# Set-up loads in the order of need, and the first block normalised beside the modulation

**Profiler page.** How to read it: one execution, slowest core, us unless ns; L and a number is a source line. 1 busy time by engine, 2 the same in 40 slices (tenths; PEclk the granted TensorE clock), 3 DMA queues, 4 the chain that set the end, 5 groups by cost and what they waited for, 6 DMA issues and landing times. The chain is left out here.

```text
span 5438.2 us, 91238 instructions
## 1 busy us (share of the span) xinstructions
PE 4896.2 (90%) x30925; PEld 1903.8 (35%) x31496; DVE 5065.5 (93%) x10206; ACT 4290.9 (79%) x3386; POOL 3554.3 (65%) x4831
## 2 busy tenths in 40 slices
PE   3888888999999999999999999999999999999954
PEld 1222223333333333333333333333333333344333
DVE  3999999999999999999999999999999999999921
ACT  1888888888888888888888888888888888888821
POOL 1566666656677666876677666776577766777543
PEclk7999999999999999999999999999999999999978
DMA  5442221344343334444334443333434433454236
GB/s 147 112 119 34 30 32 55 82 94 90 80 103 88 78 83 91 103 99 83 80 80 101 100 85 77 91 91 82 94 87 101 96 79 79 92 130 104 71 131 200
DMA packets 500531, 495.98 MB, mean 91 GB/s; under 512 B 38112, under 2 KB 411232, under 8 KB 500064
## 3 DMA queue, kind: packets, MB, share of 16 engines
q1 hardware_dynamic: 462784, 424.55, 35.0%
q0 software_dynamic: 12288, 33.57, 2.0%
q10 hardware_dynamic: 24992, 31.99, 1.8%
HBM read 363.09 MB, written 126.89 MB: 90 GB/s over the span
## 5 line engine op out<-in xcount | busy, mean ns | idle before, releaser
L868 DVE TENSOR_SCALAR_CACHE_REDUCE E<-S 128x1024 f32<-128x1024 f32 x4096 | 4795.2, 1216 | 120.9 <-PE S L716 110.2
L775 ACT ACTIVATE E<-E,row_min 128x4096 f32<-128x4096 f32 x1024 | 3799.8, 3711 | 834.9 <-DVE row_min L875 831.0
L716 PE MATMUL S<-qT,kT 128*128 128x512 bf16 x7621 | 2267.3, 383 | 295.0 <-DVE E L868 191.2
L727 PE MATMUL R<-E,wsum 128*32 128x512 f32 (+1 forms) x16384 | 1980.2, 555 | 57.2 <-POOL wsum L1092 55.7
L1088 POOL TENSOR_TENSOR rz<-zsum,minus_one 128x1 f32<-128x1 f32 x1024 | 565.3, 552 | 1305.6 <-ACT E L775 1288.0
L716 PEld LDWEIGHTS S<-qT,kT 128*128 128x128 bf16 x8192 | 594.4, 98 | 2111.2 <-DVE E L868 1518.0
L1108 POOL TENSOR_TENSOR pool_sum<-pool_sum,E 128x1024 f32<-128x1024 f32 x448 | 1076.1, 2402 | 37.4
L727 PEld LDWEIGHTS R<-E,wsum 128*32 128x32 f32 x16384 | 322.7, 108 | 932.9 <-issue 834.1
L1106 POOL TENSOR_SCALAR E<-E,rz 128x1024 f32<-128x1024 f32 x448 | 500.6, 1117 | 0.3
L679 PEld LDWEIGHTS M<-xT,w1s 128*128 128x128 f32 x2576 | 339.0, 193 | 57.5 <-issue 11.6
L690 PE MATMUL M<-w2s,hid 128*128 128x256 f32 x1288 | 334.2, 382 | 11.3 <-ACT hT L781 11.3
(11 more groups left out here) (205 smaller groups left out, 2646.7 us busy)
## 6 DMA issues: line engine op xcount, KB each, us to landing
w1s<-in_L_ffn_W SPq DMA_DIRECT2D x161, 512.0 KB
w2s<-in_L_ffn_W SPq DMA_DIRECT2D x161, 512.0 KB, 4.4
sorted_dram<-hid SPq DMA_DIRECT2D x12, 2816.0 KB, 24.3
qT<-q_dram SPq DMA_DIRECT2D x256, 128.0 KB, 6.4
kT<-k_dram SPq DMA_DIRECT2D x256, 128.0 KB, 7.1
E<-in_L_ffn_W SPq DMA_DIRECT2D x46, 512.0 KB, 4.5
bias_s<-bias_dram SPq DMA_DIRECT2D x161, 130.0 KB
xs<-sorted_dram SPq DMA_DIRECT2D x161, 128.0 KB
```

The source lines that it names most:

```text
L716: last = pe.matmul(S[n % 3][:, h, :], kT[b % 2][:, tile_cols(tile)], qT[b % 2][:, q0:q0 + 512], start=True, stop=True)
L727: last = pe.matmul(R[32 * q:32 * q + 32, h, :], wsum[T % 3][:, DH * (1 - e):DH * (3 - e)], heads[:, q, e, h, :], start=(tile == 0 and e == ...
L775: nc.scalar.activation(E[T % RING][:, :], E[T % RING][:, :], ACT.Exp, bias=row_min[T % 3][:, :], scale=-1.0, accum_out=zsum[T % 3][:, :]). ...
L868: dve.tensor_scalar(E[T % RING][:, ch * CHUNK:(ch + 1) * CHUNK].rearrange("p (h n) -> p h n", h=2), S[n % 3][:, :, :], -1.0, None, ALU.mul ...
```

**Old kernel.**

| | before |
|---|---|
| median of 3 runs | 5450.32 us (5445.09 to 5452.38) |
| profiled execution: time, span | 5439.95 us, 5438.2 us |
| busy, share of the span | VectorE 93%, TensorE 90%, ScalarE 79%, GpSimd 65% |
| first function of ScalarE starts | 24.98 us |
| modulation products, TensorE | 26.52 to 39.68 us |
| VectorE's derived rows end | 57.59 us |
| first score product | 108.62 us |

**Computes.**

```python
mod = (_silu(c) @ wmod).reshape(c.shape[0], 6, 1, -1)      # c: 2 x 256, wmod: 256 x 1536
sa, ca, ga, sb, cb, gb = (mod[:, 0], ..., mod[:, 5])
ga = (2 * (ga >= 0) - 1) * jnp.maximum(jnp.abs(ga), 0.25)  # gb the same
h = _layernorm(x) * (1 + ca) + sa
x = x + ga * attention(h, Wq, bq, Wk, bk, Wv, bv, Wo, bo)
h = _layernorm(x) * (1 + cb) + sb
x = x + gb * mixture_of_experts(h, Wg, bg, W1, b1, W2, b2, gamma, beta)   # top 2 of 8
```

**Modification.** The loads get six semaphores by their use. SyncE issues x's first block, then c, the first 512 columns of wmod, Wq, Wk, Wv and their biases, the other 1024 columns of wmod, and the expert biases. Wo, Wg, bo, gamma, beta and bg go to ScalarE's queue. TensorE forms the first 512 columns (sa and ca) of both batches, then the rest of batch 0, then the first block's turn, Q and K, then the rest of batch 1, then V. VectorE takes sa and 1 + ca of batch 0 and the scaled bq first (`first_rows`), on which ScalarE's Q and GpSimd's normalisation now wait; the other rows follow when all of the modulation is there. ScalarE rounds Q and K before it takes V. TensorE and GpSimd still wait for `rows_ready` ahead of the loop.

```diff
@@ sync engine @@
-            cload(wmod_s, wmod.rearrange("(k p) n -> p k n", p=P))
             for b in range(NB):
                 for k in range(2):
-                    cload(cT[:, k, b:b + 1], c[b:b + 1, k * P:(k + 1) * P].rearrange("b p -> p b"))
-            for dst, src in ((wq_s[:, :, :], Wq), (wk_s[:, :, :], Wk), (wv_s[:, :, :], Wv), (wo_s, Wo), (wg_s[:, :, :], Wg)):
-                cload(dst, src.rearrange("(k p) n -> p k n", p=P))
-            for dst, src, n in ((bo_r, bo, D), (gamma_r, gamma, D), (beta_r, beta, D), (bg_r[:, :], bg, NE)):
-                cload(dst, src.rearrange("(a n) -> a n", a=1).to_broadcast([P, n]))
+                    sp.dma_start(cT[:, k, b:b + 1], c[b:b + 1, k * P:(k + 1) * P].rearrange("b p -> p b"), allow_slow_non_contiguous=True).then_inc(c_in, 16)
+            sp.dma_start(wmod_s[:, :, 0:2 * D], by_rows(wmod)[:, :, 0:2 * D]).then_inc(mod_first_in, 16)
+            for dst, src in ((wq_s, Wq), (wk_s, Wk), (wv_s, Wv)):
+                sp.dma_start(dst[:, :, :], by_rows(src)).then_inc(proj_in, 16)
             for dst, src in ((bq_c, bq), (bk_c, bk), (bv_c, bv)):
-                cload(dst[:, :], src.rearrange("(k p) -> p k", p=P))
+                sp.dma_start(dst[:, :], src.rearrange("(k p) -> p k", p=P), allow_slow_non_contiguous=True).then_inc(proj_in, 16)
+            sp.dma_start(wmod_s[:, :, 2 * D:6 * D], by_rows(wmod)[:, :, 2 * D:6 * D]).then_inc(mod_rest_in, 16)
...
-            sp.wait_ge(consts_in, 16 * CONST_LOADS)
+            sp.wait_ge(expert_bias_in, 16 * 2 * NE)
@@ tensor engine @@
+            def modulation(b, n):
+
+                at = 3 * b + n
+                for k in range(2):
+                    pe.matmul(S[at // 2][:, at % 2, :], cwide[:, k, b, :], wmod_s[:, k, n * 512:(n + 1) * 512], start=(k == 0), stop=(k == 1)).then_inc(mod_ready, 1)
+
             pe.wait_ge(c_silu, 1)
...
-            last.then_inc(mod_ready, 1)
+            pe.wait_ge(mod_first_in, 16)
+            modulation(0, 0)
+            modulation(1, 0)
+            pe.wait_ge(mod_rest_in, 16)
+            modulation(0, 1)
+            modulation(0, 2)
             pe.wait_ge(consts_ready, 1)
-            for kind in PRE_PIECES:
+            pe.wait_ge(proj_in, 16 * 6)
+            for kind in ("h1T", "Q", "K"):
                 for part in range(2):
                     piece(kind, 0, part)
+            modulation(1, 1)
+            modulation(1, 2)
+            for part in range(2):
+                piece("V", 0, part)
             pe.wait_ge(rows_ready, 1)
@@ scalar engine @@
-            act.wait_ge(consts_in, 16 * CONST_LOADS)
+            act.dma_start(wo_s, Wo.rearrange("(k p) n -> p k n", p=P)).then_inc(rest_in, 16)
+            act.dma_start(wg_s[:, :, :], Wg.rearrange("(k p) n -> p k n", p=P)).then_inc(rest_in, 16)
+            for dst, src, n in ((bo_r, bo, D), (gamma_r, gamma, D), (beta_r, beta, D), (bg_r[:, :], bg, NE)):
+                act.dma_start(dst, src.rearrange("(a n) -> a n", a=1).to_broadcast([P, n])).then_inc(rest_in, 16)
+            act.wait_ge(c_in, 16 * 2 * NB)
             nc.scalar.activation(csig, cT, ACT.Exp, scale=-1.0).then_inc(c_exp, 1)
-            act.wait_ge(rows_ready, 1)
-            for kind in PRE_PIECES:
-                take(kind, 0)
+            take("h1T", 0)
+            act.wait_ge(first_rows, 1)
+            take("Q", 0)
+            take("K", 0)
             round_part(0, HI)
             round_part(0, MID)
+            take("V", 0)
@@ vector engine @@
-            dve.wait_ge(mod_ready, 1)
+            dve.wait_ge(mod_ready, 2)
+            dve.tensor_copy(sa_r[:, 0, :], S[0][:, 0, 0:D])
+            dve.tensor_scalar(c1a_r[:, 0, :], S[0][:, 0, D:2 * D], 1.0, None, ALU.add)
+            dve.wait_ge(proj_in, 16 * 6)
+            dve.tensor_scalar(bq_c[:, :], bq_c[:, :], 1.0 / D, None, ALU.mult).then_inc(first_rows, 1)
+            dve.wait_ge(mod_ready, 2 * 3 * NB)
+            dve.wait_ge(rest_in, 16 * 6)
...
-            dve.tensor_scalar(bq_c[:, :], bq_c[:, :], 1.0 / D, None, ALU.mult).then_inc(rows_ready, 1)
+            dve.sem_inc(rows_ready, 1)
@@ gpsimd engine @@
             inverse_deviation("one", 0)
-            pool.wait_ge(rows_ready, 1)
+            pool.wait_ge(first_rows, 1)
             normalise("one", xin, xin, rows_of_batch(c1a_r, 0), rows_of_batch(sa_r, 0), 0)
             take_off_high(0)
             low_parts(0)
+            pool.wait_ge(rows_ready, 1)
```

More of the change, by code:

```diff
@@ L347, in adaln_layer @@
         wo_s = E[4][:, 2560:2560 + 2 * D].rearrange("p (k n) -> p k n", k=2)
-        consts_in, bias_staged, zeros_ready, zero_filled = sem("consts_in"), sem("bias_staged"), sem("zeros_ready"), sem("zero_filled")
+        c_in, mod_first_in, mod_rest_in, proj_in = sem("c_in"), sem("mod_first_in"), sem("mod_rest_in"), sem("proj_in")
+        rest_in, expert_bias_in, first_rows = sem("rest_in"), sem("expert_bias_in"), sem("first_rows")
+        bias_staged, zeros_ready, zero_filled = sem("bias_staged"), sem("zeros_ready"), sem("zero_filled")
         x_in, x1_in = sem("x_in"), sem("x1_in")
@@ L426, in _, with by_rows @@
         def _(sp):
[L427 to L431, removed]
+            def by_rows(src):
+                return src.rearrange("(k p) n -> p k n", p=P)
             sp.dma_start(xin[:, :, :], x_blocks[0]).then_inc(x_in, 16)
-            cload(wmod_s, wmod.rearrange("(k p) n -> p k n", p=P))
             for b in range(NB):
                 for k in range(2):
-                    cload(cT[:, k, b:b + 1], c[b:b + 1, k * P:(k + 1) * P].rearrange("b p -> p b"))
-            for dst, src in ((wq_s[:, :, :], Wq), (wk_s[:, :, :], Wk), (wv_s[:, :, :], Wv), (wo_s, Wo), (wg_s[:, :, :], Wg)):
-                cload(dst, src.rearrange("(k p) n -> p k n", p=P))
-            for dst, src, n in ((bo_r, bo, D), (gamma_r, gamma, D), (beta_r, beta, D), (bg_r[:, :], bg, NE)):
-                cload(dst, src.rearrange("(a n) -> a n", a=1).to_broadcast([P, n]))
+                    sp.dma_start(cT[:, k, b:b + 1], c[b:b + 1, k * P:(k + 1) * P].rearrange("b p -> p b"), allow_slow_non_contiguous=True).then_inc(c_in, 16)
+            sp.dma_start(wmod_s[:, :, 0:2 * D], by_rows(wmod)[:, :, 0:2 * D]).then_inc(mod_first_in, 16)
+            for dst, src in ((wq_s, Wq), (wk_s, Wk), (wv_s, Wv)):
+                sp.dma_start(dst[:, :, :], by_rows(src)).then_inc(proj_in, 16)
             for dst, src in ((bq_c, bq), (bk_c, bk), (bv_c, bv)):
-                cload(dst[:, :], src.rearrange("(k p) -> p k", p=P))
+                sp.dma_start(dst[:, :], src.rearrange("(k p) -> p k", p=P), allow_slow_non_contiguous=True).then_inc(proj_in, 16)
+            sp.dma_start(wmod_s[:, :, 2 * D:6 * D], by_rows(wmod)[:, :, 2 * D:6 * D]).then_inc(mod_rest_in, 16)
             for e in range(NE):
-                cload(bias_stage[:, e, 0:NF], b1[e].rearrange("(f p) -> p f", p=P))
-                cload(bias_stage[:, e, NF:NF + D], b2[e:e + 1, :].to_broadcast([P, D]))
-            assert loads[0] == CONST_LOADS, loads
+                sp.dma_start(bias_stage[:, e, 0:NF], b1[e].rearrange("(f p) -> p f", p=P), allow_slow_non_contiguous=True).then_inc(expert_bias_in, 16)
+                sp.dma_start(bias_stage[:, e, NF:NF + D], b2[e:e + 1, :].to_broadcast([P, D])).then_inc(expert_bias_in, 16)
             def parts_out(b):
@@ L1011, in _ @@
                 part = [modr[b][:, n * D:(n + 1) * D] for n in range(6)]
-                dve.tensor_copy(sa_r[:, b, :], part[0])
-                dve.tensor_scalar(c1a_r[:, b, :], part[1], 1.0, None, ALU.add)
+                if b > 0:
+                    dve.tensor_copy(sa_r[:, b, :], part[0])
+                    dve.tensor_scalar(c1a_r[:, b, :], part[1], 1.0, None, ALU.add)
                 dve.tensor_copy(sb_r[:, b, :], part[3])
@@ L1354, in _ @@
             deviation_last(GROUP_SIZES[NG - 1] - 1)
-CONST_LOADS = 33
 _INS = ['L0_attn_X_embed', 'L0_attn_Wq', 'L0_attn_bq', 'L0_attn_Wk', 'L0_attn_bk', 'L0_attn_Wv', 'L0_attn_bv', 'L0_attn_Wo', 'L0_attn_bo', 'L0_ffn_Wg', 'L0_ffn_bg', 'L0_ffn_W1', 'L0_ffn_b1', 'L0_ffn_W2', 'L0_ffn_b2', 'L0_ffn_gamma', 'L0_ffn_beta', 'L0_c', 'L0_wmod']
```

**Predicted.** The loop, bound by VectorE's copies and TensorE's products, stays unchanged behind a serial set-up chain. To the block's turning 41, V 2.8, Q and K 2, less 1 allowed: 45 us off 5450.3 gives 5405 us, range 5395 to 5421.

**Effect.** The edit saved 0.75% of the run time.

| | before | after |
|---|---|---|
| median of 4 runs | 5449.78 us (5445.09 to 5452.38) | 5407.36 us (5407.15 to 5409.05) |
| ratio, 95% interval | | 0.9925 [0.9913, 0.9937] |
| profiled execution: time, span | 5439.95, 5438.2 us | 5407.25, 5405.5 us |
| first score product | 108.62 us | 64.87 us |

The kernel is faster by 42.4 us in the medians. The interval of the ratio, applied to 5449.78 us, gives 34 to 47 us. In the profiled pair the first score comes 43.75 us earlier; the spans differ by only 32.7. The profiled execution of the kernel before was 9.8 us under its median, the one after at its median, so the spans of this pair say less than the medians.

What follows compares the result with a forecast made beforehand.

Steps and rivals of the forecast that it cites:

- ScalarE's function at 7.5 us, 17.5 gained: Set-up start: ScalarE's first function waits for four early loads, not all 33, so starts at 7.5 instead of 24.98 us.
- Eight product records, 6 us, ahead of the first rows: First modulation products: only 8 of 24 records stand before the first block's rows, taking 6 us; done at 15, not 39.7.
- VectorE's 18 us of rows out of the chain, about 1 us left: Before the normalisation: three short VectorE operations, about 1 us, replace 18 us of row work; normalisation starts near 16.3.
- The rest of the modulation under the normalisation, if its 1 MB has landed by 17 us, and 1 us allowed: During the normalisation: TensorE's remaining modulation fits beneath it if its wmod data lands by 17; 1 us of loss allowed.
- V out of the chain between K and the rounding, 2.8: Between K's taking, over at 72.89, and the rounding at 75.70: V leaves the chain, gaining 2.8 us.
- Q and K faster by 1 to 3 us, 2 taken: Q and K products: TensorE comes to them with work just behind it and may run them 1 to 3 us faster.
- Store and reload of the split Q and K of equal length: End of set-up: store and reload of the split parts, up to the first score at 108.62, keep their length; no gain.
- The loop unchanged: Loop over the tiles: the change touches nothing in it, so it follows unchanged, shifted 45 us earlier.

Runs made afterwards that it cites:

- the run with the pause: The changed kernel with the rest of batch 0's modulation moved behind K, leaving TensorE without work during the normalisation; one run, 5408.86 us.

**Why the prediction was right, and where its steps were off.**

The main cause of the 42.4 us: work left the serial chain ahead of the first score product, which came at 64.87 us instead of 108.62. The largest piece is VectorE's row work: the first block's normalisation starts once VectorE has formed the three things that it and Q need, and no longer waits for all of the modulation (12 products, which the trace shows as 24 records) and 18 us of derived rows. The larger part is the order of the work, not the loads. With the new order alone, and the wait for all 33 loads left in, the first score came at 75.86 us and the kernel took 5415.57 us against 5448.12 for the kernel before in the same comparison; with the new loads alone it came at 102.07, and the kernel took 5442.67. The 43.75 us split so, by the starts in the two traces:

| step of the chain | before | after | gained |
|---|---|---|---|
| to ScalarE's first function | 24.98 | 12.39 | 12.59 |
| function to the normalisation | 32.72 | 6.63 | 26.09 |
| normalisation to Q's first product | 5.86 | 5.52 | 0.34 |
| Q's first product to K taken | 9.33 | 5.83 | 3.50 |
| K taken to the rounding | 2.81 | 0.09 | 2.72 |
| rounding to the first reload | 10.14 | 10.15 | -0.01 |
| reload to the first score | 22.78 | 24.26 | -1.48 |

The prediction said that the set-up is a serial chain for whose end the loop waits, and that the loop follows shifted: 45 us from the chain, 5405 us. The trace gives 43.75, the medians 42.4, the time 5407.4. Its steps:

- **ScalarE's function at 7.5 us, 17.5 gained: wrong, 12.39 and 12.59.** It assumed that c, now issued first, would land at least as fast as in the kernel before (5.7 us after issue). The last of the four loads took 9.6. With ScalarE's own six loads issued behind its function, c landed in 2.3 us at most and the function started at 4.84. So the loads that the change put on the second queue delayed c, and the first 512 columns of wmod with it (landed 10.9 us after issue with them, 3.6 without). The Trainium skill, in "DMA: Bandwidth & Descriptors", section "Queues, rings and completion order", says that each DMA engine goes round between the queues for which it has work; the trace agrees in that 512-byte loads wait longer beside a busy second queue (9.6 against 2.3 us). This term alone was 4.9 too large.
- **Eight product records, 6 us, ahead of the first rows: wrong, 3.8.** VectorE's first rows wait for only two products, those of batch 0, and each product is two records, so 4 of the 24; batch 1's stand behind. From 14.29 to 18.08 are 3.8 us. I read the order on TensorE and not the count that VectorE waits for. This gave back 2.2 us.
- **VectorE's 18 us of rows out of the chain, about 1 us left: right.** The three short operations and GpSimd's start took 0.94 us (18.08 to 19.02), and the rest of the rows ended at 50.91, before anything needed them.
- **The rest of the modulation under the normalisation, if its 1 MB has landed by 17 us, and 1 us allowed: the landing wrong, 19.45.** TensorE then worked without a gap up to the turn (its transposing of the normalised block) at 23.16; the normalised block had been ready since 22.82 (21.55 + 1.27). So this path, and not c, set the turn, by 0.34 us: with the 1 MB landing as it did, an earlier c could not have brought it forward. To the turn the prediction had 40 us (41 less 1), the trace has 38.47.
- **V out of the chain between K and the rounding, 2.8: right, 2.72.**
- **Q and K faster by 1 to 3 us, 2 taken: the mechanism right, the size too small, 3.50.** All of the products of Q and of K ran at the full clock (granted 1.00), where before they ran at half (0.50). When the rest of batch 0's modulation was taken out from under the normalisation, the granted clock was 0.50 again and that stretch took 9.41 us instead of 5.83. The Trainium skill's "TensorE: Matmul & The Clock Gate", section "Part 1: The HAM clock gate", has the two levels, 1.2 GHz when idle and 2.4 GHz when busy; the traces agree, 0.50 in the kernel before, where TensorE came from 21.95 us of idle time, and 1.00 in the changed one, where it came from work. The turn of the block gained from the same clock, which the prediction did not count: from its first product to Q's are 1.38 us instead of 1.93.
- **Store and reload of the split Q and K of equal length: the store right, the reload 1.48 us longer.** In the kernels that keep the old loads the reload took 22.78 and 23.10 us, in the four with the new loads 23.72 to 24.26. The cause stays open.
- **The loop unchanged: as far as can be measured.** 43.75 gained before the first score and 42.4 in the medians agree within an interval of 34 to 47. The kernel before alone spread over 16 us in 13 runs of one comparison (5439.79 to 5455.79), so a few us in the loop would not be seen.

Up to the turn the prediction was 1.5 us too high and in the reload 1.5, against 1.5 too low for Q and K and 0.5 for the turn. That the sum came within 1.3 us of the trace is in part luck, and so is the size of the first part: a function 4.9 us late cost little, because the shorter product term gave back 2.2 and the last part of wmod held the turn nearly as long anyway.

The run in which c landed early shows this. Its function started 7.55 us earlier, but bv and the last part of wmod, issued over 5 us earlier, landed only 1.0 and 0.4 us earlier. TensorE then came to that part from 6.94 us of idle time and ran its products at half the clock, and the first score came 1.15 us later than with the change as made. An early c with the rest of batch 0's modulation moved behind K, and the normalisation no longer waiting for bv, was not tried.

**What to carry to other kernels.**

Where a loop starts on the result of a serial set-up, each microsecond taken out of that chain came off the whole time here, as far as the noise lets one see (43.75 in the chain, 42.4 in the medians). Give the first block only the rows that it needs, and let the engine that forms the others do so beside its later steps. Split waits bring little while the work behind them still stands in the old order (6.55 us here, against 10.99 with the new order). An early landing is worth only what the next wait leaves of it: look at the slowest of a group of loads, not at its median, and then at what the chain waits for behind it. Useful work just ahead of short products kept TensorE's clock up here (5.83 us for Q and K instead of 9.41).

**What the runs showed of the hardware.**

- Four loads of 512 bytes landed 9.6 us after issue at worst with six other loads issued on the second queue in the same 3 us, and 2.3 us at worst without them, though 256 KB of x was ahead of them on their own queue in both. The last 1 MB of wmod landed at 19.45 us in the first case and at 19.07 in the second, although it was issued 5.5 us earlier in the second.
- TensorE, back from 6.94 us of idle time, ran at a granted clock of 0.50: its weight loads, 0.43 us apart before the idle time, were 0.85 apart behind it. At this clock the 16 records of 256 columns of Q and K took 7.5 us instead of 4.0 (3.75 + 3.78 in the run with the pause against 1.97 + 1.99 in the changed kernel).
- The granted clock did not tell the pace of the first products. These windows and weight loads of the kernel before have them:

```profile
29.00:33.00 4.00, 4.00 (x7) 1.58 (x6) 0.00 (x0) 0.00 (x0) 0.13 (x1) 1.00 0.00 1
33.00:40.00 7.00, 6.68 (x16) 2.66 (x14) 0.28 (x1) 0.00 (x0) 0.00 (x0) 1.00 0.00 0
```

```profile
30.10 0.34 PEld L744 LDWEIGHTS S<-E 128*128 128x128 f32 x1 [0.52 <-issue]
30.95 0.34 PEld L744 LDWEIGHTS S<-E 128*128 128x128 f32 x1 [0.52 <-issue]
31.79 0.19 PEld L744 LDWEIGHTS S<-E 128*128 128x128 f32 x1 [0.50 <-issue]
32.22 0.19 PEld L744 LDWEIGHTS S<-E 128*128 128x128 f32 x1 [0.24 <-issue]
```

The clock reads 1.00 in both windows; the weight loads of equal products begin 0.85 us apart up to 31.79 and 0.43 apart from there. The traces of all six kernels begin in this way, with the clock's row at 1.00 and the weight loads 0.85 us apart. The first products of this launch should be costed at the half pace whatever the clock's row says.
